# A mixture of experts after attention: down weights and first tile loaded earlier, last y kept in SBUF, closing Silu into PSUM

**Profiler page.** One profiled execution on the slowest core, in us unless ns is written; L12 is line 12 of the kernel. 1 busy time (PEld: TensorE's weight loads), 2 busy tenths in 40 slices (PEclk: granted clock), 3 DMA queues, 4 the chain that ended last, 5 costly groups with the idle time before them and its releaser, 6 DMA issues. The chain is left out here.

```text
span 2803.7 us, 45798 instructions
## 1 busy us (share of the span) xinstructions
PE 2537.3 (90%) x14626; PEld 1727.8 (62%) x14627; DVE 1312.9 (47%) x3173; ACT 1146.4 (41%) x2597; POOL 536.0 (19%) x479
## 2 busy tenths in 40 slices
PE   6999997999955699999999999999999995999992
PEld 6454544555535466665666656666666665999992
DVE  5445351122215455555556555655555652333335
ACT  3212111111113366665666656666566661222221
POOL 3000003444423233421111101101101100111113
PEclk7999998999975799999999999999999997999996
DMA  5010104865424422322111121111111106666795
GB/s 192 15 45 30 45 15 158 263 187 162 118 53 135 134 79 82 100 79 68 37 37 37 52 52 37 37 37 52 51 40 37 32 16 249 237 237 240 240 342 198
DMA packets 146334, 298.79 MB, mean 107 GB/s; under 512 B 16720, under 2 KB 104800, under 8 KB 135648
## 3 DMA queue, kind: packets, MB, share of 16 engines
q1 hardware_dynamic: 125280, 254.96, 28.6%
q0 software_dynamic: 20992, 43.07, 5.9%
HBM read 196.13 MB, written 68.30 MB: 94 GB/s over the span
## 5 line engine op out<-in xcount | busy, mean ns | idle before, releaser
L1347 DVE CUSTOM_DVE_ANT_0 at_p<-at_ps,atk_mask 128x640 f32<-128x640 f32 (+7 forms) x512 | 372.5, 750 | 304.3 <-PE at_ps L1201 168.8
L1258 ACT ACTIVATE at_p<-at_p,at_nmax 128x640 f32<-128x640 f32 (+7 forms) x512 | 394.2, 772 | 227.6 <-DVE at_nmax L1347 165.3
L1265 ACT ACTIVATE at_pT<-at_ps 128x512 f32<-128x512 f32 (+1 forms) x640 | 333.8, 550 | 186.1 <-PE at_ps L1211 183.0
L1290 POOL TENSOR_TENSOR at_qkT<-at_raw,at_swapped 128x1024 f32<-128x1024 f32 x64 | 151.3, 2364 | 1086.4 <-DVE at_swapped L1362 1086.1
L1201 PE MATMUL at_ps<-at_qkT 64*128 64x512 f32 (+3 forms) x1536 | 320.3, 522 | 19.3 <-DVE at_nmax L1347 15.3
L1211 PE MATMUL at_ps<-atk_ident,at_p 128*128 128x128 f32 x2304 | 323.6, 277 | 2.6 <-ACT at_raw L1271 1.9
L1211 PEld LDWEIGHTS at_ps<-atk_ident,at_p 128*128 128x128 f32 x2304 | 258.6, 141 | 109.0 <-issue 79.1
L1222 PE MATMUL at_ps<-at_pT,at_v 128*64 128x256 f32 (+1 forms) x2560 | 279.1, 365 | 0.1
L1498 PEld LDWEIGHTS moe_ps<-moe_xT,moe_w 128*128 128x128 f32 x2304 | 270.8, 193 | 5.2 <-ACT moe_xT L1531 1.6
L1498 PE MATMUL moe_ps<-moe_xT,moe_w 128*128 128x128 f32 x2304 | 271.4, 276 | 0.9 <-ACT moe_xT L1531 0.9
L1183 PE MATMUL at_ps<-atk_h,atk_w 128*128 128x512 f32 x512 | 250.3, 622 | 15.5 <-SPq L1074 15.2
(11 more groups left out here) (203 smaller groups left out, 3254.6 us busy)
## 6 DMA issues: line engine op xcount, KB each, us to landing
moe_w<-in_w_w SPq DMA_DIRECT2D x72, 1028.0 KB, 4.4
at_swapped<-at_raw SPq DMA_DIRECT2D x256, 128.0 KB, 2.3
atk_w<-in_w_qkv SPq DMA_DIRECT2D x32, 384.0 KB
slot_in<-ex_zero SPq DMA_DIRECT2D x9, 1032.0 KB
moe_xs<-slot_in SPq DMA_DIRECT2D x72, 129.0 KB
xn_n<-n_stage SPq DMA_DIRECT2D x8, 1024.0 KB, 4.6
ex_wg<-in_w_eg SPq DMA_DIRECT2D x16, 512.0 KB
ex_wu<-in_w_eu SPq DMA_DIRECT2D x16, 512.0 KB
```

The lines of the kernel that those rows point to most:

```text
L1258: act.activation(buf, buf, ACT.Exp, bias=nmax[:, unit:unit + 1], scale=-1.0, accum_out=rsum[:, unit:unit + 1]).then_inc(exp_done, 1)
L1265: act.activation(dst, ring[RING_BANK[part][ev]][:, 0:(i1 - i0) * P].rearrange("p (k c) -> p k c", c=P), ACT.Copy).then_inc(t_read, 1)
L1290: pool.tensor_tensor(out=qkT[x][:, :].rearrange("p (m t) -> p m t", m=2)[:, :, half * CH:(half + 1) * CH], in0=raw[half][:, :].rearrange(" ...
L1347: dve.tensor_tensor_reduce(out=p[unit % LAG][:, 0:(n[0] + 1) * P], in0=scores(*n), in1=mask[:, T - (n[0] + 1) * P:T], scale=-1.0, scalar=3 ...
```

**Starting point.**

| what | value |
|---|---|
| time, median of 3 runs | 2793.81 us (2791.97 to 2796.38) |
| the profiled execution: its time, its span | 2805.46 us, 2803.7 us |
| TensorE busy | 2537.3 us (90%) |
| VectorE busy | 1312.9 us (47%) |
| ScalarE busy | 1146.4 us (41%) |
| GpSimd busy | 536.0 us (19%) |
| TensorE busy, 2085 to 2314 us (end of attention) | 226.17 of 229 us, DMA engines 0.12 busy |
| TensorE busy, 2320 to 2347 us (between the stages) | 0.69 of 27 us, DMA engines 0.79 busy |
| TensorE busy, 2745 to 2804 us (end of experts, closing pass) | 7.48 of 59 us, DMA engines 0.67 busy |

**Reference program.**

```python
# second layer; x is 4 x 1024 x 256, float32
xn = _layernorm(x)
s = _L1_attn_ref(xn, ...)     # 16 heads of 64, causal, rotary; out @ Wo
g = _silu(_L1_ffn_ref(xn, ...))
x = x + s * g

def _L1_ffn_ref(x, Wr, br, Wl1, bl1, Wl2, bl2, biases_N):   # 8 experts, top 2, H = 512
    ...
    h_NM2H = einsum('md,ndh->nmh', x_MD, Wl1) + bl1[:, None, :]
    a_NMH, b_NMH = h_NM2H[..., :H], h_NM2H[..., H:]
    y_NMD = einsum('nmh,nhd->nmd', silu(a_NMH) * b_NMH, Wl2) + bl2[:, None, :]
    y_MD = einsum('mn,nmd->md', ew_MN, y_NMD)
```

**Modification.** The scopes are nested differently: the down weights `w2`, the first buffers of up weights and rows, and `y` belong to a scope opened ahead of attention; attention's row buffers for the scatter are parts of `w2`. In the last sequence SyncE loads an eighth of `w2` after each pair, then the first tile's rows and up weights. The last sequence's y is neither copied, stored, cleared nor loaded again; the closing pass reads it in place. The biases are loaded in the experts' stage, after the second tile's weights. In the closing pass ScalarE writes the Silu into PSUM, and VectorE multiplies it there by y and adds x from there.

```diff
@@ attention
-        y, y_stage = s.sb("y", TB * C), s.sb("y_stage", TB * C)
+        y, y_stage = d.at_y, s.sb("y_stage", TB * C)
-            rows = [s.sb(f"rows{u}", TB * ROW) for u in range(2)]
+            rows = [d.moe_w2[:, u * TB * ROW:(u + 1) * TB * ROW] for u in range(2)]
...
             act_on("last", it + PAIRS - 1, PAIRS - 1, 1)
-            end(nb - 1)
...
+                part = E1 * KH * C // PAIRS
+                def moe_weights(at):
+                    cols = slice(at * part, (at + 1) * part) if isinstance(at, int) else ds(at * part, part)
+                    sp.dma_start(d.moe_w2[:, cols], d.w["w2"][:, cols]).then_inc(d.moe_in, 16)
+                sp.wait_ge(sent, 16 * TOP * NT)
                 with sp.Fori(0, PAIRS // 2 - 2) as i:
                     for u in range(2):
                         pair(i * 2 + (it + u), u, *next_w(i, u))
+                        moe_weights(i * 2 + u)
...
                 pair(it + PAIRS - 2, 0, None, wo_of(PAIRS - 1))
-                store(nb - 1)
-                sp.wait_ge(y_out, 16 * nb + ONE)
+                moe_weights(PAIRS - 2)
+                moe_weights(PAIRS - 1)
+                first = sp.value_load(d.tile_expert[0:1, 0:1], min_val=0, max_val=E1 - 1)
+                sp.dma_start(d.moe_xs[:, :], d.xd[0:P, :]).then_inc(d.moe_x_in, 16)
+                sp.dma_start(d.moe_w1[:, :], d.w["w1"][ds(first * P, P), :]).then_inc(d.moe_w_in, 16)
+                sp.wait_ge(y_out, 16 * (nb - 1) + ONE)
...
                 run(dve, act_on, end=end)
+                dve.wait_ge(w_added, nb * (16 * PAIRS) + 16 + ONE)
@@ moe
+        def y_part(g):
+            kept = NCH - TB // TC
+            return part(ya, g) if g < kept else part(d.at_y, g - kept)
+        def gate_part(g):
+            return part(s.all_banks, g % 4)
...
-                for j in range(DEEP):
+                for j in range(1, DEEP):
                     rows(j)
                     weights(j)
-                    if j == 0:
-                        for dst, src in ((d.moe_ident, d.ident), (d.moe_w2, d.w["w2"]), (d.moe_b2, d.w["bl2"])):
-                            sp.dma_start(dst[:, :], src).then_inc(consts, 16)
+                    if j == 1:
+                        sp.dma_start(b2[:, :], d.w["bl2"]).then_inc(b2_in, 16)
...
                 for g in range(NCH):
                     act.wait_ge(summed, g + 1 + ONE)
-                    act.activation(z_part(g), z_part(g), ACT.Silu).then_inc(squashed, 1)
+                    if g >= 4:
+                        act.wait_ge(out_done, g - 4 + 1 + ONE)
+                    act.activation(gate_part(g), z_part(g), ACT.Silu).then_inc(squashed, 1)
...
-                dve.wait_ge(consts, 16 * 3 + ONE)
+                dve.wait_ge(b2_in, 16 + ONE)
...
-                    dve.tensor_tensor(out=z_part(g), in0=z_part(g), in1=part(ya, g), op=ALU.mult).then_inc(gated, 1)
+                    dve.tensor_tensor(out=gate_part(g), in0=gate_part(g), in1=y_part(g), op=ALU.mult).then_inc(gated, 1)
...
-                    dve.tensor_tensor(out=part(xa, g), in0=z_part(g), in1=part(xa, g), op=ALU.add).then_inc(out_done, 1)
-                dve.wait_ge(ya_in, 16 * B + ONE)
+                    dve.tensor_tensor(out=part(xa, g), in0=gate_part(g), in1=part(xa, g), op=ALU.add).then_inc(out_done, 1)
+                dve.wait_ge(ya_in, 16 * (B - 1) + ONE)
@@ build
-            attention(nc, d, "at", 0, B, True)
-        with ExitStack() as weights:
-            k = Scope(nc, "moe_in", weights)
-            ...
-            moe(nc, d)
+            with ExitStack() as late:
+                k = Scope(nc, "late", late)
+                d.moe_w2, d.moe_w1, d.moe_xs, d.at_y = k.sb("w2", E1 * KH * C), k.sb("w1", W1COLS), k.sb("xs", ROW), k.sb("y", TB * C)
+                ...
+                attention(nc, d, "at", 0, B, True)
+                moe(nc, d)
```

More of the change, by code:

```diff
@@ L1136, in _ @@
                         pair(i * 2 + (it + u), u, *next_w(i, u))
+                        moe_weights(i * 2 + u)
                 pair(it + PAIRS - 4, 0, d.w["qkv"][(PAIRS - 1) * P:PAIRS * P, :], wo_of(PAIRS - 3))
+                moe_weights(PAIRS - 4)
                 pair(it + PAIRS - 3, 1, None, wo_of(PAIRS - 2))
+                moe_weights(PAIRS - 3)
                 pair(it + PAIRS - 2, 0, None, wo_of(PAIRS - 1))
-                store(nb - 1)
-                sp.wait_ge(y_out, 16 * nb + ONE)
+                moe_weights(PAIRS - 2)
[4 more added lines that the diff above has]
+                sp.wait_ge(y_out, 16 * (nb - 1) + ONE)
                 if scatter:
                     sp.wait_ge(numbered, 16 + ONE)
+                sp.wait_ge(d.moe_in, 16 * PAIRS + ONE)
+                sp.wait_ge(d.moe_x_in, 16 + ONE)
+                sp.wait_ge(d.moe_w_in, 16 + ONE)
             @block.tensor
@@ L1280, in row_parts @@
                 def row_parts(j):
-                    return rows[j % 2][:, :].rearrange("p (t c) -> p t c", c=ROW)
+                    return rows[j % 2].rearrange("p (t c) -> p t c", c=ROW)
                 def load_rows(j):
@@ L1386, in moe @@
         s = Scope(nc, "moe", ctx)
-        w2, b2, ident, consts = d.moe_w2, d.moe_b2, d.moe_ident, d.moe_in
+        w2, ident = d.moe_w2, d.at_ident
         DEEP = 4
-        w1 = [s.sb(f"w1{q}", W1COLS) for q in range(DEEP)]
-        xs = [s.sb(f"xs{q}", ROW) for q in range(DEEP)]
+        b2 = s.sb("b2", E1 * C)
+        w1 = [d.moe_w1] + [s.sb(f"w1{q}", W1COLS) for q in range(1, DEEP)]
+        xs = [d.moe_xs] + [s.sb(f"xs{q}", ROW) for q in range(1, DEEP)]
         xT = [s.sb(f"xT{u}", C) for u in range(2)]
@@ L1394, in moe @@
         to = [s.sb(f"to{u}", 1, I32) for u in range(2)]
-        ya, xa = s.sb("ya", NT * C), s.sb("xa", NT * C)
+        ya, xa = s.sb("ya", (NT - TB) * C), s.sb("xa", NT * C)
         ps = s.banks()
-        x_in, scattered = s.sems("x_in", DEEP), s.sems("scattered", software=True)
+        x_in, w_in = ([first] + s.sems(n, DEEP - 1) for n, first in (("x_in", d.moe_x_in), ("w_in", d.moe_w_in)))
+        b2_in, scattered = s.sem("b2_in"), s.sems("scattered", software=True)
         ya_in, xa_in, z_in, stored = s.sem("ya_in"), s.sem("xa_in"), s.sems("z_in", NCH), s.sem("stored")
         summed, squashed, gated, out_done = s.sem("summed"), s.sem("squashed"), s.sem("gated"), s.sem("out_done")
-        w_in = s.sems("w_in", DEEP)
         xt_ps, xt_done, a_ps, b_ps, silu_done, hid_done, y_ps, y_added, y_done = (s.sem(x) for x in (
@@ L1452, in _ @@
                         if b < B:
-                            sp.dma_start(tiles(ya[:, b * TB * C:(b + 1) * TB * C], TB),
-                                         d.y[b * T:(b + 1) * T, :].rearrange("(t p) c -> p t c", p=P)).then_inc(ya_in, 16)
+                            if b < B - 1:
+                                sp.dma_start(tiles(ya[:, b * TB * C:(b + 1) * TB * C], TB),
+                                             d.y[b * T:(b + 1) * T, :].rearrange("(t p) c -> p t c", p=P)).then_inc(ya_in, 16)
                             sp.dma_start(tiles(xa[:, b * TB * C:(b + 1) * TB * C], TB),
@@ L1480, in _ @@
             def _(pe):
-                pe.wait_ge(consts, 16 * 3 + ONE)
+                pe.wait_ge(d.moe_in, 16 * PAIRS + ONE)
                 def turn(j, q, i):
@@ L1646, in build @@
                 normalize(nc, "n1", d, False)
-            attention(nc, d, "at", 0, B, True)
-        with ExitStack() as weights:
-            k = Scope(nc, "moe_in", weights)
[L1650 to L1653, removed]
-            moe(nc, d)
+            with ExitStack() as late:
+                k = Scope(nc, "late", late)
+                d.moe_w2, d.moe_w1, d.moe_xs, d.at_y = k.sb("w2", E1 * KH * C), k.sb("w1", W1COLS), k.sb("xs", ROW), k.sb("y", TB * C)
+                d.moe_in, d.moe_w_in, d.moe_x_in = k.sem("w2_in"), k.sem("w1_in"), k.sem("xs_in")
+                k.start()
+                attention(nc, d, "at", 0, B, True)
+                moe(nc, d)
 def kernel(**inputs):
```

**Predicted.** The prediction saw the change acting at two seams where TensorE is idle, after attention and in the closing pass. Gains of 25 + 10 - 1 = 34 us gave 2760 us, between 2751 and 2769.

**Effect.** New time over old: 0.9887, so faster.

The kernel after takes 2762.21 us (median of 4 runs, 2760.36 to 2763.51); the kernel before, run beside it, 2793.36 us (4 runs, 2791.97 to 2796.38). The ratio is 0.9887 with a 95% interval of 0.9869 to 0.9904, so the change saves 27 to 37 us, 31 us by the medians, which is 1.1%.

The account below looks back on a forecast made before the run.

Parts of the forecast that it names:

- 25 in the seam: Between attention and the experts: weights and first tile already there, y's copy and store gone, TensorE's 28.2 us wait shrinks, gaining 25 us.
- 10 in the closing pass: Closing pass: with the gate in PSUM, VectorE takes 1.2 us per operation throughout and ends near 2788.6 instead of 2798.9; gains 10 us.
- less 1 for the weights loaded in attention and for barriers: Eight 512 KB transfers in attention, DMA engines 0.12 busy, and a barrier or two elsewhere together cost 1 us.
- 3 us for closing and opening scopes: Between attention and the experts: closing and opening the scopes is what stays of TensorE's wait, put at 3 us.
- about 3.5 us behind: End of the closing pass: VectorE finishes about 3.5 us after GpSimd.
- done near 2788.6: Closing pass: VectorE's work ends near 2788.6 us instead of 2798.9.
- 2.4 us each: Closing pass: GpSimd's last three chunks take 2.4 instead of 3.2 us each.
- both engines working in SBUF alone: Closing pass: VectorE and GpSimd hold each other up when both work in SBUF alone; VectorE takes 3.36 instead of 1.21 us.
- the danger: Attention: eight transfers ahead of the rotary swaps each hold TensorE up 5 us, costing 40 us, kernel 2800 us; chance of slower 0.03.

**Why the prediction held, and where it was off.**

The main cause of the measured saving is that TensorE's wait between attention and the experts (the seam) is nearly gone. In the kernel before, TensorE began to turn the rows of its first tile 28.2 us after the last y update; in the kernel after it did so 2.55 us after it. Up to the third tile, from where both run alike, the seam gives 26 us of the 34.5 us by which the kernel after is shorter than a second profile of the kernel before (2761.7 against 2796.2 us). The timed saving is 31 us, with 27 to 37 us as its interval; the difference to 34.5 us is within the spread of single executions, as the kernel before took between 2792.87 and 2801.56 us in 13 of them.

The forecast was 34 us: 25 in the seam and 10 in the closing pass, less 1 for the weights loaded in attention and for barriers. That the sum came so near is in part luck, as the closing pass gave 2 us less than forecast and the seam and the tiles together about 2 us more.

- **The seam was forecast at 25 us and gave 26.** The forecast took away the copy and store of y and the wait for weights, biases and first rows, and left 3 us for closing and opening scopes (parts of the program with buffers of their own, with a barrier of all engines at the start). These 3 us measured 2.55. With y stored and loaded again, but all else as in the change, the seam took 6.3 us more; with the down weights loaded only at the start of the experts' stage it took 13.1 us more, and TensorE was released by that transfer. What is left of the 26 us, about 7, belongs to the first tile's rows and weights, to the biases that no longer stand before TensorE, to the scopes, and, with 0.6 to 0.8 us, to faster multiplications in the first tile; no run splits the rest.
- **The closing pass was forecast at 10 us and gave about 8; this term was mis-sized.** The mechanism was right: VectorE's operations fell from 3.3 to 1.2 us beside GpSimd. With only the closing pass put through PSUM, and all else as before, the kernel took 2788.52 us, 0.9971 of before (0.9959 to 0.9983), and its closing pass 8.4 us less than in the second profile of the kernel before. The step that failed is the end of VectorE's work, put "about 3.5 us behind" GpSimd, "done near 2788.6", which is 31.6 us after the first load. It ended 33.5 us after it, 1.9 us later. GpSimd's last addition ended 28.9 us after the first load instead of the 28.1 that the forecast implies: its last three additions had been put at 2.4 us each, and with the waits for their loads they took 8.2 us. VectorE ended 4.6 us behind GpSimd, as ScalarE's Silu (1.03 us), a product and two sums (1.23 and 2.35 us) follow; 3.5 us has room for one sum, but the kernel issues the sum of the seventh chunk only after the product of the eighth. From VectorE's end to the end of the span it then took 5.6 us, where it had been 4.8. The DMA engines are now 0.96 busy in the pass (0.82 before), and GpSimd waits for a load before each addition, so a faster VectorE would probably gain little by itself; no run shows this.
- **The condition for the slow operations was forecast as both engines working in SBUF alone.** It is the operands read that count: with only the sum reading both operands from SBUF, the sum took 2.13 us beside GpSimd and the product, which reads one from PSUM and writes to SBUF, 1.23. The Trainium skill states this in "SBUF — State Buffer", section "Who interferes with whom": a VectorE instruction with two SBUF inputs contends with a GpSimd instruction that reads SBUF, and one with at most one SBUF input, outside the 2-port performance modes, does not. The traces agree with both halves, with 3.35 us (product and sum in SBUF) and 2.13 us (the sum alone) against 1.23.
- **The cost in attention was forecast at 1 us together with the barriers, and the danger at 5 us for each of eight transfers.** The last sequence took 330.6 us with the eight transfers and 330.6 us in the kernel before; in the kernel after with only these transfers moved to the experts' stage it took 330.7. The DMA engines had been 0.12 busy there, and the rotary swaps in the same queue (transfers of 128 KB) landed 2.4 us after their issue (median), against 2.3 us in the kernel before.
- **Not forecast: 1.3 to 1.6 us in the tiles,** by the two profiles of the kernel before. One load of y (1,024 KB) is gone from beside the last tiles' weights; with y stored and loaded again, 1.4 us came back.

The 42 us between the two first profiles are not the size of the change: 6.9 us of them were a slower first sequence of attention in that one execution of the kernel before, which a second profile (358.0 us instead of 364.1) did not repeat.

**What to carry to other kernels.**

At the border of two stages, look for what the first engine of the next stage waits for: a load that depends on nothing of the earlier stage can be issued in that stage, in parts, where transfers are idle, and its price there can be read from the stage's length before and after. Where VectorE and GpSimd work side by side on SBUF, as in this closing pass, let VectorE read one of its two operands from PSUM; and look at what the pass waits for next, here the transfers, before counting on more. Compare two traces stage by stage, and take a second profile where their difference is larger than that of the timed runs.

**What was not expected of the hardware.**

A VectorE operation that reads both operands from SBUF did not simply stretch beside GpSimd: GpSimd's additions and VectorE's operations went in lockstep, one of each every 3.28 us, where GpSimd alone takes 2.34 us and VectorE starts one every 1.14 us. With one such operation in each chunk (the sum alone reading both operands from SBUF) VectorE kept up and ended 4.6 us behind GpSimd, as in the change; with two, as in the kernel before, it ended 11.3 us behind.

TensorE's clock fell to its lower level even with the short wait. In the table by stretches of the kernel after, the granted clock was 0.50, the lower level of 1.2 GHz, from 2314.2 to 2317 us, after a wait of 4.3 us, and 1.00 (2.4 GHz) from 2321 on:

```profile
2314.20:2317.00 2.80, 2.24 (x9) 1.88 (x10) 0.00 (x0) 1.67 (x2) 0.00 (x0) 0.50 0.47 100
2317.00:2321.00 4.00, 4.00 (x29) 3.81 (x27) 0.00 (x0) 1.14 (x4) 0.00 (x0) 0.78 0.98 408
2321.00:2327.00 6.00, 5.53 (x43) 5.30 (x43) 2.25 (x8) 1.91 (x6) 0.00 (x0) 1.00 1.02 415
```

In the kernel before, the first tile's 32 multiplications came after 30 us of waiting:

```profile
2347.37 6.18 PE L1498 MATMUL moe_ps<-moe_xT,moe_w 128*128 128x128 f32 x32 [0.47 <-ACT moe_xT L1531]
```

They took 6.18 us there (5.98 in the second profile of that kernel) and 5.42 us after the 4.3 us of waiting; the second tile's took 3.84 us in all three profiles. In the kernel with y stored and in the one with the down weights loaded late, the first tile's took 5.93 us after 10.0 us of waiting and 5.91 us after 16.8. Against the second tile, the first paid 1.6 us after the shortest wait and 2.1 to 2.3 us after the longest: cutting the wait to 4.3 us saved only a quarter to a third of this price.
